# Adding the rows of a mixture of experts into the output by indirect stores, with new batch groups and an earlier W2 preparation

## The edit

- The lists cover batches (0, 1) and (2, 3); each has 23 tiles, 46 together as before.
- The sends of batches 0 and 1 go, in two halves each, into the heads of batches 2 and 3; those of batch 2 go before the third store of the tile stage, those of batch 3 before the fourteenth.
- POOL writes one copy of the normalised rows; the second copy of each is made by a DMA.
- W2 is transposed, scaled and split one expert at a time in the last six heads' steps and the first drain step, in a buffer that holds all eight; the first down product waits for the end of it.
- The gate is multiplied into the routing weight. The residual is stored to `out` early, and the result rows are added to `out` by indirect stores with an add. Each such store waits until the one before it has landed, as both may hold the same token. The read back and the final adding up are gone.

```diff
-GROUPS = ((0, 1, 2), (3,))
+GROUPS = ((0, 1), (2, 3))
...
+        W2_AT = {G - H + 2: (0,), G - H + 3: (1,), G - H + 4: (2,), G - H + 5: (3,), G - H + 6: (4, 5),
+                 G - 1: (6,), G: (7,)}
 
         def w2_uses(g):
-            at = (g - G) * W2_USES // LAG
-            return range(at, at + W2_USES // LAG) if g >= G else ()
+            return W2_AT.get(g, ())
...
+            def copy_rows(b):
+                sp.wait_ge(hn_s, b + 1)
+                sp.dma_start(ZR[:, b % 2, :, 1, 0:D], ZR[:, b % 2, :, 0, 0:D]).then_inc(hn2_s, 16)
+
+            def begin_out(b):
+                sp.wait_ge(hx_s, b + 1)
+                sp.dma_start(out[b].rearrange("(t p) d -> p t d", p=P),
+                             X[:, b * NT:(b + 1) * NT, :]).then_inc(out_s[b], 16)
...
-            tokens = moe_rows.rearrange("(k b t p) d -> b p k t d", k=2, b=B, p=P)
-            for b in range(B):
...
-                for k in range(2):
-                    sp.dma_start(YL[:, b % 2, k, :, :], tokens[b, :, k, :, :]).then_inc(yl_s[b % 2], 16)
...
+            for n in range(Y_N):
+                sp.wait_ge(sc_s[n], 16 * len(range(n, MT, Y_N)))
...
             def down(i):
                 pe.wait_ge(ulo_s, i + 1)
+                if i == 0:
+                    pe.wait_ge(w2lo_s, W2_USES)
...
             tile_T(0)
-            pe.wait_ge(w2lo_s, W2_USES)
...
-                if 1 <= b <= B - 1 and hs == H - 1:
-                    send(b - 1)
+                if 2 <= b < B and hs in (0, 2):
+                    send(b - 2, NT2 * hs // 2, NT2)
...
+                for n in w2_uses(g - 1):
+                    w2_lo(n)
...
             def store_row(i):
                 pool.wait_ge(y_s, i + 1)
+                for b in MG[GROUP_OF[i]].batches if i == MG[GROUP_OF[i]].tile0 else ():
+                    pool.wait_ge(out_s[b], 16)
+                if i:
+                    pool.wait_ge(sc_s[(i - 1) % Y_N], 16 * ((i - 1) // Y_N + 1))
                 pool.indirect_dma_start(
-                    moe_rows, bass.IndirectOffsetOnAxis(HT[:, i % HT_N, ROW_ID:ROW_ID + 1].bitcast(U32), 0),
-                    Y[:, i % Y_N, :], None, bounds_check=2 * B * S - 1, oob_is_err=False)\
+                    out.rearrange("b s d -> (b s) d"), bass.IndirectOffsetOnAxis(HT[:, i % HT_N, ROW_ID:ROW_ID + 1].bitcast(U32), 0),
+                    Y[:, i % Y_N, :], None, bounds_check=B * S - 1, oob_is_err=False, compute_op=ALU.add)\
                     .then_inc(sc_s[i % Y_N], 16)
...
             for i in range(MT):
                 if i == 1:
                     post_hn(B - 1)
-                if i == 10:
+                if i == 2:
+                    send(B - 2)
+                if i == 13:
                     send(B - 1)
                 store_row(i)
-                if i >= MT - 8 and (MT - 8 - i) % 2 == 0 and (i - MT + 8) // 2 < B - 1:
-                    final((i - MT + 8) // 2)
```

More of the change, by code:

```diff
@@ L1 @@
 from contextlib import ExitStack
+import math
 import numpy as np
@@ L142, in sem, with sb @@
             return ctx.enter_context(nc.semaphore(name))
-        def sb(scope, name, shape, dt=F32):
-            return scope.enter_context(nc.sbuf_tensor(name, shape, dt))
+        def sb(scope, name, shape, dt=F32, side="left"):
+            return scope.enter_context(nc.sbuf_tensor(name, shape, dt, side=side))
         X = sb(ctx, "x_res", [P, B * NT, D])
@@ L203, in block_kernel @@
         x1T = sb(sa, "x1T", [P, B, S])
-        EA = sb(sa, "xprobs_ff", [P, B, FJ * S])
+        EA = sb(sa, "xprobs_ff", [P, B, FJ * S], side="right")
         qxT = sb(sa, "qxT", [P, B, S])
@@ L225, in block_kernel @@
         Li = sb(sbk, "router_idx", [P, NT, E_], U32)
[L226 to L229, removed]
+        early = ExitStack()
+        xnT_hi = [sb(early, f"xnT_hi{b}", [P, S], F32R, "right") for b in range(B - 1)]
+        xnT_lo = [sb(early, f"xnT_lo{b}", [P, S], F32R, "right") for b in range(B - 1)]
+        xnT_hi.append(sb(sbk, "xnT_hi_last", [P, S], F32R))
+        xnT_lo.append(sb(sbk, "xnT_lo_last", [P, S], F32R))
+        KVY = sb(early, "kv_y", [P, NT, 2 * KVH, P], side="right")
+        kro = sb(early, "k_rope_tmp", [P, 2, KVH, P], side="right")
         T1 = sb(sbk, "q_cos", [P, 2, S])
@@ L232, in block_kernel @@
         Qr = sb(sbk, "q_rope", [P, 2, S])
-        kT = sb(sbk, "kT", [P, 2, KVH, S])
-        Vint = sb(sbk, "v_int", [P, 2, NT, KVH, P], F32R)
+        kT = [sb(early, "kT_even", [P, KVH, S], side="right"), sb(sbk, "kT_odd", [P, KVH, S])]
+        Vint = [sb(early, "v_int_even", [P, NT, KVH, P], F32R, "right"),
+                sb(sbk, "v_int_odd", [P, NT, KVH, P], F32R)]
+        sb(early, "unused", [P, S], side="right")
         kvmax, kvmin, kvscl, kvinv, kvlo, kvhi, kvtmp = (sb(sbk, f"kv_{n}", [P, B * NT * 2 * KVH]) for n in
@@ L245, in block_kernel @@
         ab.close()
+        early.close()
+        scaled = ExitStack()
+        W2S = sb(scaled, "w2_scaled", [P, E_, EC, 2, D], side="right")
+        scaled.close()
+        W2T = sb(ctx, "w2T_hi_lo", [P, E_ * EC * 2 * D], F32R, "right")
         AB_BYTES = 4 * (H * (D + D // 2) + 2 * 2 * KVH * P + 4 * S + P + H)
@@ L250, in block_kernel @@
         sb(ctx, "kept", [P, (AB_BYTES + KEPT_BYTES) // 4])
-        W2T = sb(ctx, "w2T_hi_lo", [P, E_ * EC * 2 * D], F32R)
-        w2tmp = sb(ctx, "w2_scaled", [P, 2, EC, D])
         HT = sb(ctx, "tile_rows", [P, HT_N, ROW])
@@ L260, in block_kernel @@
         Y = sb(ctx, "moe_rows", [P, Y_N, D])
-        YL = sb(ctx, "moe_tokens", [P, 2, 2, NT, D])
         bank = [ctx.enter_context(nc.psum_tensor(f"bank{i}", [P, 512], F32)) for i in range(8)]
@@ L297, in block_kernel @@
         raw_s = [sem(f"raw{g}_loaded") for g in range(4)]
-        out_s, filled_s, fill_s = sem("out_stored"), sem("rows_filled"), sem("fill_ready")
+        filled_s, fill_s = sem("rows_filled"), sem("fill_ready")
+        out_s = [sem(f"out{b}_begun") for b in range(B)]
         sent_s = [sem(f"hn_rows{b}_sent") for b in range(B)]
@@ L301, in block_kernel @@
         sc_s = [sem(f"moe_rows{n}_stored") for n in range(Y_N)]
-        yl_s = [sem(f"moe_tokens{n}_loaded") for n in range(2)]
         const_s, hn2_s = sem("constants_made"), sem("hn_copied")
@@ L344, in block_kernel @@
         w2t_s, w2s_s, w2hi_s, w2lo_s = sem("w2T_done"), sem("w2T_scaled"), sem("w2T_hi_ready"), sem("w2T_lo_ready")
-        hTt_s, hThi_s, hTlo_s, gate_s, upmm_s, silu_s, up_s, upT_s, uhi_s, ulo_s, y_mm, y_s, fin_s = (sem(n) for n in
+        hTt_s, hThi_s, hTlo_s, gate_s, upmm_s, silu_s, up_s, upT_s, uhi_s, ulo_s, y_mm, y_s = (sem(n) for n in
             ("tile_hnT_done", "tile_hnT_hi_ready", "tile_hnT_lo_ready", "gate_done", "up_done", "silu_ready",
-             "up_ready", "upT_done", "upT_hi_ready", "upT_lo_ready", "down_done", "moe_row_ready", "final_ready"))
+             "up_ready", "upT_done", "upT_hi_ready", "upT_lo_ready", "down_done", "moe_row_ready"))
         def kv_bank(b, t):
@@ L418, in block_kernel @@
         W2G = 4
-        W2_STEP = G - H - LAG
+        W2_STEP = G - H - LAG - 1
+        W2_AT = {G - H + 2: (0,), G - H + 3: (1,), G - H + 4: (2,), G - H + 5: (3,), G - H + 6: (4, 5),
+                 G - 1: (6,), G: (7,)}
         def w2_uses(g):
-            at = (g - G) * W2_USES // LAG
-            return range(at, at + W2_USES // LAG) if g >= G else ()
-        def w2_bank(n):
-            return bank[(0, 1, 5)[n % 3]]
+            return W2_AT.get(g, ())
         def w2_part(n, lo):
@@ L437, in block_kernel @@
         sorted_rows = nc.dram_tensor("sorted_rows", (SORT_ROWS, ROW), F32, kind="Internal").ap()
-        moe_rows = nc.dram_tensor("moe_out", (2 * B * S, D), F32, kind="Internal").ap()
         FILL_ROWS = Hres[:, :, :].rearrange("p t d -> p (t d)")[:, 0:FILL * ROW].rearrange("p (r c) -> p r c", c=ROW)
@@ L466, in _ @@
             sp.dma_start(RAW1[:, 0:FT * P], raw3_in).then_inc(raw_s[3], 16)
+            def copy_rows(b):
[5 more added lines that the diff above has]
+                             X[:, b * NT:(b + 1) * NT, :]).then_inc(out_s[b], 16)
+            for b in range(B - 1):
+                copy_rows(b)
+                begin_out(b)
             for i in range(MT):
                 g = MG[GROUP_OF[i]]
+                if i == HT_N + 2:
+                    copy_rows(B - 1)
+                    begin_out(B - 1)
                 if i == g.tile0:
@@ L652, in prep_kv @@
                 wh = WkvT_hi[:, :, :]
-                pe.matmul(dst, tok(xnT_hi[:, b, :], t), wh, start=True, stop=False)
-                pe.matmul(dst, tok(xnT_lo[:, b, :], t), wh, start=False, stop=False)
-                pe.matmul(dst, tok(xnT_hi[:, b, :], t), WkvT_lo[:, :, :], start=False, stop=True)\
+                pe.matmul(dst, tok(xnT_hi[b], t), wh, start=True, stop=False)
+                pe.matmul(dst, tok(xnT_lo[b], t), wh, start=False, stop=False)
+                pe.matmul(dst, tok(xnT_hi[b], t), WkvT_lo[:, :, :], start=False, stop=True)\
                   .then_inc(kv_mm, 1)
```

(68 more changed lines are left out.)

## The computation

```python
x = x + tanh(g_xattn[0]) * xattn(layernorm(x), ctx_1024, ...)
x = x + tanh(g_ffn[0]) * ffn(layernorm(x), ...)
# ffn:
h = hidden + o @ qgroup(w_o).T                 # o: attention, 8 heads of 128
hn = rms(h, g2)
probs = softmax(hn @ w_gate.T)
tv, ti = top_k(probs, 2); tv = tv / sum(tv)    # rw[token, expert] = tv
for e in range(8):
    up = silu(hn @ qgroup(w1[e]).T) * (hn @ qgroup(w3[e]).T)
    moe = moe + rw[:, e:e+1] * (up @ qgroup(w2[e]).T)
return h + moe
```

## The kernel as it stood

| | |
|---|---|
| median of 3 runs | 652.42 us (650.91 to 654.5) |
| profiled execution | 651.33 us, span 649.4 us, granted clock 0.891 |
| busy PE / DVE / ACT / POOL | 505.3 / 494.7 / 329.0 / 376.3 us |
| first gate product of a tile | starts at 496.2 us |
| first and last store of result rows | start at 516.92 and 639.11 us |
| 500 to 600 us: PE busy | 93.5 us of 100 |
| 470 to 500 us: PE busy, granted clock | 17.5 us of 30, 0.56 |
| 620 to 649 us: PE busy, POOL busy | 13.4 us, 17.8 us of 29 |

### Its profile

One profiled execution on the slowest core, in us unless ns is written; L12 is line 12 of the kernel. 1 busy time (PEld: TensorE's weight loads), 2 busy tenths in 40 slices (PEclk: granted clock), 3 DMA queues, 4 the chain that ended last, 5 costly groups with the idle time before them and its releaser, 6 DMA issues.

```text
span 649.4 us, 10717 instructions
## 1 busy us (share of the span) xinstructions
PE 505.3 (78%) x3106; PEld 418.7 (64%) x3106; DVE 494.7 (76%) x1365; ACT 329.0 (51%) x773; POOL 376.3 (58%) x623
## 2 busy tenths in 40 slices
PE   3685798842988999877698866997757898999990
PEld 3664758831655679655587645775546787999990
DVE  8989996989898987976688775886913458777771
ACT  2564475214576675663456745665523263455540
POOL 3106758354348963986737867766673164643373
PEclk9976988965899999897798968999965899999996
DMA  8960113000000000000000000000011011221222
GB/s 328 399 270 1 61 55 114 1 1 1 0 2 2 0 2 2 1 1 26 9 1 2 0 10 25 1 1 2 16 47 38 4 39 46 66 58 44 84 79 71
DMA packets 20218, 30.96 MB, mean 48 GB/s; under 512 B 2719, under 2 KB 17064, under 8 KB 19394
## 3 DMA queue, kind: packets, MB, share of 16 engines
q1 hardware_dynamic: 17666, 26.04, 11.6%
q0 software_dynamic: 2496, 4.24, 2.0%
HBM read 15.41 MB, written 15.78 MB: 48 GB/s over the span
## 4 chain that ended last, share of the span: by engine, by line
PE 33%; DVE 33%; POOL 16%; ACT 9%; issue 7%; DMA 1%; POOLq 0%; SPq 0%; DVEq 0%; ACTq 0%
PE bank L505 4%; PE bank L736 4%; POOL sorted_rows L1895 4%; DVE neg_max L1173 3%; PE bank L671 3%; PE bank L885 3%; ACT probsT_hi L1613 3%; ACT probs L1599 3%; PE bank L754 2%; DVE bn_parts L920 2%; DVE raw_odd L989 2%; POOL probs L1860 2%; POOL raw_odd L1741 2%; DVE probsT_lo L1191 2%; DVE z_norm_hn_rows L936 1%
## 5 line engine op out<-in xcount | busy, mean ns | idle before, releaser
L736 PE MATMUL bank<-kT,q_rope 128*128 128x256 f32 (+3 forms) x256 | 99.7, 487 | 12.3 <-ACT probs L1599 11.0
L1860 POOL TENSOR_SCALAR probs<-probs,inv_sum 128x512 f32<-128x512 f32 (+3 forms) x128 | 65.9, 534 | 57.9 <-DVE inv_sum L1181 57.9
L1191 DVE SCALAR_TENSOR_TENSOR probsT_lo<-bank,kv_scale,probsT_hi 128x512 fp32r<-128x512 f32 (+3 forms) x128 | 65.6, 542 | 39.1 <-ACT probsT_hi L1613 39.0
L1599 ACT ACTIVATE probs<-bank,neg_max 128x256 f32<-128x256 f32 (+3 forms) x128 | 67.2, 535 | 43.0 <-DVE neg_max L1173 42.9
L1940 POOL DMA_INDIRECT moe_out<-moe_rows,tile_rows x46 | 45.5, 989 | 71.4 <-DVE moe_rows L1421 66.8
L1613 ACT ACTIVATE probsT_hi<-bank,kv_scale 128x512 fp32r<-128x512 f32 (+3 forms) x128 | 64.6, 536 | 25.9 <-PE bank L754 25.7
L754 PE MATMUL bank<-consts,probs 128*128 128x128 f32 x320 | 49.9, 292 | 21.5 <-POOL probs L1860 21.5
L736 PEld LDWEIGHTS bank<-kT,q_rope 128*128 128x128 f32 x256 | 42.7, 205 | 29.9 <-ACT probs L1599 15.9
L1173 DVE TENSOR_REDUCE neg_max<-bank 128x1 f32<-128x256 f32 (+3 forms) x128 | 56.3, 479 | 1.6 <-PE bank L739 1.4
L754 PEld LDWEIGHTS bank<-consts,probs 128*128 128x128 f32 x320 | 38.4, 151 | 27.1 <-POOL probs L1860 23.2
L721 PE MATMUL bank<-xnT_hi,wqT_int 128*128 128x256 f32 x128 | 39.5, 327 | 19.1 <-DVE q_sin L1165 18.9
(11 more groups left out here) (279 smaller groups left out, 1507.9 us busy)
## 6 DMA issues: line engine op xcount, KB each, us to landing
sorted_rows<-h_res SPq DMA_DIRECT2D x9, 975.0 KB, 25.5
raw_odd<-in_raw SPq DMA_DIRECT2D x2, 1792.0 KB, 10.2
tile_rows<-sorted_rows SPq DMA_DIRECT2D x46, 65.0 KB, 1.9
moe_tokens<-moe_out SPq DMA_DIRECT2D x8, 256.0 KB, 3.4
raw_even<-in_raw SPq DMA_DIRECT2D x1, 1792.0 KB, 7.4
raw_even<-in_raw SPq DMA_DIRECT2D x1, 1280.0 KB, 9.3
pack<-in_pack SPq DMA_DIRECT2D x1, 1152.0 KB
x_res<-in_x SPq DMA_DIRECT2D x4, 256.0 KB, 3.7
```

The source lines that it names most:

```text
L736: pe.matmul(bank[bk][:, at:at + w], tok(Qr[:, g % 2, :], qt), kT[:, b % 2, h // REP, 0:w], start=True, stop=False)
L1191: ins = dve.scalar_tensor_tensor(PTl[:, c:c + w], bank[bk][:, at:at + w], kvscl[:, v:v + 1], PTh[:, c:c + w].bitcast(F32), ALU.mult, ALU.s ...
L1599: ins = act.activation(EB[:, g % 3, E_AT[qt]:E_AT[qt] + w], bank[bk][:, at:at + w], ACT.Exp, bias=nmx[:, g % 4, qt:qt + 1], accum_out=esum ...
L1860: ins = pool.tensor_scalar(e, e, rinv[:, g % 4, qt:qt + 1], 1.0, ALU.mult, ALU.mult)
```

## A guess before measuring

Waiting, adding stores were to set the pace at 3.15 us a tile, above PE's 2.46: 492 + 46 x 3.15 + 7 + 20 - 6, less 4, plus 2.3 and 2, gives 658 us; predicted 657, range 636 to 679.

## Measured

Run time went up by 12.3%.

The changed kernel takes 732.52 us (median of 4 runs, 729.85 to 736.48); the kernel before took 651.88 us beside it. The ratio is 1.1235, with a 95% interval of 1.1172 to 1.1297: slower by about 81 us.

A forecast was written before the change was run, and what follows sets the result against it.

The forecast's parts named there:

- The side given the best chance (slower): Whole kernel: chance 0.47 that the change makes it slower, against 0.36 faster and 0.17 within half a per cent.
- The mechanism of the wait: Result stores: each adding store waits for the one before to land, 2.3 us, then 0.77 us to the next start.
- the price of the add: Result stores: adding lengthens the period from 3.07 us a tile to more likely 3.15, above PE's 2.46.
- The sum: Whole kernel: 492 + 46 x 3.15 + 7 + 20 - 6, less 4, plus 2.3 and 2, giving 658 us.
- POOL's other work in the chain: Between result stores: post_hn 7 us and sixteen sends of 1.27 us, less 6 that overlap landings.
- The change takes about 25 us off: Path to the first result store: 11.6 us for sends and 13.7 for W2 saved, first store near 492 us.
- smoother heads: Attention heads: spreading the sends makes the heads run smoother, about 4 us less.
- The two waits: End of attention: batch 2's sends holding POOL before the last head's scaling, 11.6 us, and W2 preparation, 13.7 us.
- The early W2 work: Last heads: moving W2 preparation there saves 13.7 us behind them and gives back 6 us inside them.
- The 11.6 us of the sends: End of attention: batch 2's eight sends hold POOL from 464.91 to 476.54; taking them away saves 11.6 us.
- The end: From last result store to end of run: without reading rows back it shrinks from 10.3 to about 3 us.
- The strongest way to the other side: Result stores: short wake-up after a landing and free add, a store taking 2.7 us, giving 637 us; faster had chance 0.36.

## Looking back

### Why the prediction was wrong

The prediction was 657 us, with a range up to 679; the time is 732.5 us. The side given the best chance (slower) came true, and for the reason that was named, but the size was far off.

**The main cause.** Each of the 46 stores of result rows now adds into the output and waits until the one before has landed. This takes 4.09 us a tile (3.2 us from start to landing and 0.9 us to the next start), where PE needs 2.46 us. Put into the kernel before by itself, it took that kernel from 651.1 to 722.0 us, 71 of the 81 us; with the old stores put back into the changed kernel, the time fell from 732.5 to 669.4 us. It is the wait that makes the add cost. From the 669.4 us with the old stores, the wait without the add gave 704.6 us, the add without the wait 676.5 us, and both together (with the gate and the residual moved as well) give the 732.5 of the changed kernel, even though that one spares the reading back at the end (the end after the last store is 3.2 us long; it is 13.8 us with the old stores put back). Without the wait an adding store is mostly hidden behind PE, whereas in a chain its whole way to the landing is paid for every tile.

**The mechanism of the wait was right, its period was mis-sized.** The prediction named the wait as what would set the pace, with 2.3 us to landing and 0.77 us to restart, "3.07 us a tile if adding costs nothing". That was right: with the wait and a plain store the trace shows 2.2 and 0.84 us. The step that failed is the price of the add, put at 0.08 us on top, for a period of 3.15. The add lengthens POOL's own instruction from 0.98 to 1.56 us and the landing from 2.3 to 3.2 us, and the period is 4.09 us. The sum had 46 periods of 3.15, 145 us; measured are the 45 periods between 46 stores at 4.09, 184 us. That is 39 us of the miss of 74. POOL's other work in the chain, forecast at a net 21 us, took 22. No row of before held an adding store; the range should have been wide upward in place of narrow.

The page "DMA: Bandwidth & Descriptors" of the Trainium skill puts the fixed part of a DMA issued by GpSimd at about 2.0 us (Anatomy of one DMA), most of it the confirmation that the last byte has landed. The plain indirect stores here land in 2.1 us at best and 2.3 in the median, which agrees; the adding ones, 2.7 at best and 3.2 in the median, lie above it. The same page (Rules for kernel authors) says that an accumulating DMA reads its destination and writes it later, that another write in between is lost, and that one has to wait for the earlier DMA's semaphore. This is why the wait could not simply be left out while two tiles may hold the same token; no run here tried it.

**"The change takes about 25 us off" the way to the first store: it took off nothing.** Predicted was a first store near 492 us, and 4 us more off for smoother heads; measured is 518.4, as late as before (516.9). That is 30 us of the miss, and three things show in the traces:
- The two waits, 11.6 us of sends and 13.7 us of W2 work, were added as if everything behind them stood ready. It did not: with both away, PE, ACT, DVE and POOL still pass the last two heads to each other, and from the last query sum of the heads to the first gate product the time fell by only 5.5 us (39.7 to 34.2).
- The early W2 work was to gain 13.7 us at the end and to cost 6 inside the heads. It cost more than it gained: with the old stores in place, the first gate product started at 497.6 us with it and at 494.2 with W2 put back behind the heads. In the heads it goes through one PSUM bank, and DVE had the routing in front of its scaling; PE stood 5.2 us there, within the 34.2 us. Apart from that, the last query sum came 7.6 us later than before. Putting W2 back brought the last query sum 4.7 us forward and made the kernel 4.3 us faster (669.4 to 665.1). Where the rest of the 7.6 us comes from was not settled.
- The 11.6 us of the sends could not be had by themselves either. With the old stores and the early W2 work, putting the sends back into the last head delayed the first gate product from 497.6 to 509.3 us, 11.7 us. But with the sends away and W2 behind the heads it came at 494.2 us, only 2.0 us before that of the kernel before, which has both at the end (496.2; the groups and the row copies differ too). The last head was scaled 6.3 us earlier there (470.28 against 476.54 us), and the W2 work through one bank took most of it back. The sends were also not gone but moved among the first tiles, where they hold the result stores: with them back in the heads the kernel took 665.7 us instead of 669.4.

**The end was right.** About 3 us were forecast from the last store to the end, and 3.2 were measured, 7 us less than before. It is all that the adding stores are seen to give.

**The strongest way to the other side,** a period of 2.7 us and 637 us, needed a quick restart and a free add. Neither came: the restart took 0.84 to 0.9 us, and the add 0.9 us more to the landing.

**What stays open.** With the old stores the changed kernel is 18 us slower than the kernel before. In its trace 12.1 us of that lie between the first and the last store, 10.5 of them up to the 19th, where two sets of sends stand instead of one; 3.5 us lie at the end, where two batches instead of one have to be added up, and 0.7 us in front. Putting W2 back alone or the sends back alone gives about 4 us each. Both together were not tried, and how the rest is shared between the groups, the copies by DMA and the one PSUM bank for W2 was not settled. Nor was a cheaper order of the adding stores tried: a token goes to two different experts, so two tiles of one expert never hold the same token, and the wait is needed only between tiles of different experts.

### What to carry to other kernels

Before a read back is replaced by stores that add in place, take the time from start to landing of one such DMA plus the restart of the issuing engine, and compare it with the time that a tile has: where two DMAs may touch the same row this whole way comes once for each tile, not once for each run. Here the end with its reading back and adding up is 10 us long; the chain that replaced it made the kernel 71 us slower. A wait is worth on the path only what the work behind it can use: take away the wait, and read what would come ready next, before two waits in a row are added up.

### What the runs showed of the hardware

- An indirect store of 128 rows of 512 bytes with a float32 add takes 1.56 us on POOL instead of 0.98, and 3.2 to 3.3 us from start to landing instead of 2.2 to 2.3. The longer times were the same whether the adding stores waited for each other or not.
- After a landing POOL started the next indirect store about 0.9 us later with an add (median of 31 gaps, 0.82 to 1.19) and 0.84 without (median of 22, 0.82 to 1.13). After a row of DVE for which it had waited it was much the same, 0.77 to 0.98 us at the 18th to 39th store of the kernel before.
- PE's granted clock was lower where PE had gaps: 1.00 of full speed (2.4 GHz) from 580 to 620 us before, where PE was busy all the time; in the mean 0.71 from 680 to 720 us after, where it was busy for 19.64 of 40 us. The stores set the pace there; what the lower clock cost by itself was not measured.
